# Three row norms of a graph network moved into the stages around them, and tile copies left out

## The chip, the cores and the metric

The kernel runs as one program on one core of a Trainium2 chip. TensorE is called PE here, VectorE DVE, ScalarE ACT, GpSimd POOL, and SyncE SP, which issues DMAs. The metric is the device time of one execution in microseconds (us).

## What is computed

Two layers over 3125 nodes of 256 values and 100000 edges. Before each part the node rows are normalized; the change touches the last three of these four norms.

```python
xn = _layernorm(x, axis=-1)
x = x + _L0_gnn_ref(xn, edge_index, ...) + _L0_mix_ref(xn[None], ...)[0]
x = x + _L0_ffn_ref(_layernorm(x, axis=-1)[None], ...)[0]        # n1, ahead of route
xn = _layernorm(x, axis=-1)                                      # n2, ahead of batch_norm
x = x + _L1_gnn_ref(xn, src, dst, ...) + _L1_mix_ref(xn[None], ...)[0]
x = x + _L1_ffn_ref(_layernorm(x, axis=-1)[None], ...)[0]        # n3, ahead of last_ffn
```

`_layernorm` is `(x - m) / sqrt(v + eps)` over a row. `_L0_ffn_ref` is a mixture of 16 experts in which each node takes its best two. `_L1_gnn_ref` begins with a batch norm, that is, with the mean and variance of each of the 256 columns over all nodes:

```python
mean = jnp.mean(feat, axis=0)
var = jnp.var(feat, axis=0)
h = (feat - mean) * jax.lax.rsqrt(var + EPS) * gamma + beta
feat_in, feat_out = h @ W_in + b_in, h @ W_out + b_out
```

`_L1_ffn_ref` is a feed-forward layer (256 to 1024 to 256) whose result is added for the better half of the nodes alone.

## The kernel before

The nodes stand in 25 tiles (`NT`) of 128 rows by 256 columns, the last with 53 rows. Two strips hold all tiles in SBUF for the whole program: `RES`, the running sum x, and `XN`, its normalized rows. The program is a row of stages, called one after the other in `run`. Each stage is a block with one instruction stream for each engine, a barrier at its end, and a second small block in which POOL clears the stage's semaphores; an engine that is done early waits at the barrier. Within a stage engines hand tiles to each other by semaphores. `steps(eng, count, unroll, lag, step)` writes the loop over tiles out in code, `tile(i, u, k, ...)` gives the tile that a step handles k steps late, and `need` is a wait that is left out for values of zero or less. `Fori` is a loop on the engine itself. `drain` lets an engine's pipeline run empty, so that the next instruction can read what the one before wrote.

The stages that matter here, in their order:
- `project`: PE transposes the rows of `XN` and multiplies them; DVE copies each row tile into `p_rows` (L795) for PE and does the rest of the arithmetic.
- `att_rows`, `att_nodes`, `att_out`: the edge softmax; att_out adds its normalized result to `RES` in a `Fori` loop (L1266 to L1270).
- `norm_rows("n1")`: DVE runs `bn_stats` over 25 tiles of `RES` (L1724), finishes mean and deviation in `finish_stats` with ACT's square root, and writes `XN` (L1731).
- `route`: clears the expert table `xs_tab` in DRAM; copies each row tile into `r_rows` (L1788), PE transposes it and makes 16 logits, DVE adds them up (`r_LG`, L1792) and works out the two experts and their `SLOT`. Then POOL copies a tile's rows and slots (L1907, L1908), waits for both copies, and scatters the rows into `xs_tab` by two indirect DMAs (L1912).
- `experts`: PE's matmuls for 64 expert tiles.
- `combine`: POOL copies a tile's two slots (L2061), waits, and gathers two result tiles by indirect DMAs (L2065); DVE adds them to `RES` with their gates (L2075).
- `norm_rows("n2")`.
- `batch_norm`: PE sums `XN` over the nodes (L2173, L2175); DVE takes the mean off and squares (L2127, L2129), PE sums the squares (L2184), ACT takes the root (L2157); in a last loop DVE scales (L2140), adds beta into `b_rows` (L2143) and copies the tile back into `HB` (L2145), PE transposes and multiplies (L2198, L2199, L2206), DVE writes `FIO` (L2150).
- `pair_sums`, `gates`: sums over edges, then the gated update, which writes `RES` last (L2391).
- `norm_rows("n3")`, then `last_ffn`: SP loads weights, ACT copies row tiles (`f_rows`, L2555), PE transposes them (L2582) and ACT copies the result to SBUF (L2558), in five groups of five tiles; DVE meanwhile works out which nodes are in the better half.

`place_pairs(pool, count)` (L724) writes into POOL's stream that many of 800 indirect DMAs that build a table of node pairs (L735), each of which waits for the landing of an earlier one. They are spread over the stages in which POOL has time, with 40 in project, 34 in att_out, 23 and 2 in route, 105 in experts and the last 25 in batch_norm.

Of the kernel before, what the change touches and what calls it, by code (L numbers as in the profile page):

```python
# [230 lines left out]
class Kernel:  # L231
# [520 lines left out]
    def project(self):  # L752
# [3 lines left out]
        s_row, s_tr, s_tt, s_mm = (self.sem(f"p_{x}") for x in ("row", "tr", "tt", "mm"))  # L756
        s_kv, s_vq = self.sem("p_kv"), self.sem("p_vq")
        s_out = [self.sem(f"p_out{i}") for i in range(2)]
        with ExitStack() as c:
            W, bias, q01 = self.pW, self.pbias, self.q01  # L760
            row = self.sb(c, "p_rows", [P, 2, D])
# [6 lines left out]
            with nc.Block() as block:  # L768
# [17 lines left out]
                def _(dve):  # L786
# [39 lines left out]
                def _(pe):  # L826
                    def step(i, u):
                        on, t, r = tile(i, u, 0, NU, NT)
                        if on:
                            pe.wait_ge(s_row, t + 1)  # L830
                            need(pe, s_tt, t - 1)
                            pe.transpose(pt[r % 2][:, 0, :], row[:, r % 2, 0:P], self.identf[:, :])
                            pe.transpose(pt[r % 2][:, 1, :], row[:, r % 2, P:], self.identf[:, :]).then_inc(s_tr, 1)
# [353 lines left out]
    def att_out(self):  # L1187
# [6 lines left out]
        with ExitStack() as c:  # L1194
# [10 lines left out]
            with nc.Block() as block:  # L1205
# [23 lines left out]
                def _(dve):  # L1229
# [35 lines left out]
                    with dve.Fori(0, NT) as t:  # L1265
                        dve.tensor_scalar(ACC[:, at(t), 0:D], ACC[:, at(t), 0:D], mean[:, at(t)], rstd[:, at(t)], ALU.subtract, ALU.mult)  # L1266
                        dve.drain()
                        dve.tensor_tensor(ACC[:, at(t), 0:D], ACC[:, at(t), 0:D], vec[:, 1, :], ALU.mult)
                        dve.drain()
                        dve.tensor_tensor(RES[:, at(t), :], RES[:, at(t), :], ACC[:, at(t), 0:D], ALU.add)  # L1270
# [442 lines left out]
    def norm_rows(self, which):  # L1713
        nc, XN, RES = self.nc, self.XN, self.RES
        s_st, s_sd = self.sem(which + "_st"), self.sem(which + "_sd")
        with ExitStack() as c:
            st = self.sb(c, which + "_stats", [P, NT, 6])
            mean, rstd = self.sb(c, which + "_mean", [P, NT]), self.sb(c, which + "_rstd", [P, NT])
            with nc.Block() as block:

                @block.vector
                def _(dve):
                    with dve.Fori(0, NT) as t:
                        dve.bn_stats(st[:, at(t), :], RES[:, at(t), :])  # L1724
                    dve.drain()
                    self.finish_stats(dve, st, mean[:, :], rstd[:, :], NT).then_inc(s_st, 1)
                    dve.wait_ge(s_sd, 1)
                    dve.reciprocal(rstd[:, :], rstd[:, :])
                    dve.drain()
                    with dve.Fori(0, NT) as t:  # L1730
                        dve.tensor_scalar(XN[:, at(t), :], RES[:, at(t), :], mean[:, at(t)], rstd[:, at(t)], ALU.subtract, ALU.mult)  # L1731

                @block.scalar
                def _(act):
                    act.wait_ge(s_st, 1)
                    act.activation(rstd[:, :], rstd[:, :], ACT.Sqrt, bias=self.eps[:, :]).then_inc(s_sd, 1)


    def route(self, ctx, xs_tab):
# [7 lines left out]
        s_in, s_row, s_tr, s_tt, s_mm, s_lg, s_d, s_e, s_oh, s_pf, s_z, s_slot, s_cp, s_turn = (n(f"r_{x}") for x in (  # L1747
            "in", "row", "tr", "tt", "mm", "lg", "d", "e", "oh", "pf", "z", "slot", "cp", "turn"))
        s_sc = self.soft_sems("r_sc", NU)
        with ExitStack() as c:  # L1750
# [17 lines left out]
            with nc.Block() as block:  # L1768
# [10 lines left out]
                def _(dve):  # L1779
# [920 lines left out]
```

## Time and profile before

The kernel takes 6200.64 us, the median of three runs (6189.42 to 6203.54). The profiled execution took 6198.15 us; the span of its records is 6196.3 us. Over the span PE is busy for 72%, DVE 57%, POOL 54% and ACT 29%, and the granted clock of PE is 0.85 of full speed in the mean.

The stretches of the stages that the change touches, in us from the span's start, with the busy time of each engine. The clock is the one granted to PE, in parts of 2.4 GHz: 0.50 is its lower level of 1.2 GHz.

| stretch | stage | PE | DVE | ACT | POOL | clock |
|---|---|---|---|---|---|---|
| 1943 to 2047 | project | 77.17 | 84.12 | 15.55 | 80.28 | 0.96 |
| 3979 to 4007 | n1 | 0 | 22.28 | 0.32 | 0 | 0.50 |
| 4007 to 4180 | route | 33.00 | 33.77 | 11.11 | 113.30 | 0.50 |
| 4575 to 4662 | combine | 0 | 24.23 | 0.28 | 53.44 | 0.50 |
| 4662 to 4690 | n2 | 0 | 22.47 | 1.32 | 0 | 0.50 |
| 4690 to 4788 | batch_norm | 84.62 | 68.85 | 10.09 | 51.23 | 0.94 |
| 5680 to 5912 | gates | 228.63 | 63.20 | 29.60 | 0 | 0.98 |
| 5912 to 5940 | n3 | 0 | 22.47 | 1.60 | 0 | 0.52 |
| 5940 to 6197 | last_ffn | 214.33 | 133.72 | 69.14 | 0 | 0.90 |

A busy time near a stretch's length names the engine that sets the pace there. Where all are well below it, the engines wait for each other or for transfers.

### The profile page before, as it was taken

The numbers are of one execution on the slowest core, as the hardware profiler recorded it, in microseconds if no ns is written. First come the engines' busy times: TensorE is split into PE (matmuls) and PEld (weight loads), VectorE is DVE, ScalarE is ACT, GpSimd is POOL, SyncE is SP. The second block draws the span as 40 slices with busy tenths as digits, with TensorE's granted clock in tenths as the row PEclk, the third lists the DMA queues.
The fourth block names the chain that finished last, engine by engine and source line by source line (L and its number), as shares of the span: only waits on it lengthen the run. The fifth ranks groups of instructions, "written<-read, shape, count | busy, mean of one in ns | idle before, by whom it ended". The sixth has DMA issues, their size and how long they took to land. (4 is left out here: it accounts for less than half of the span.)

```text
span 6196.3 us, 70481 instructions
## 1 busy us (share of the span) xinstructions
PE 4437.4 (72%) x20233; PEld 3121.9 (50%) x20233; DVE 3539.2 (57%) x7038; ACT 1797.3 (29%) x5528; POOL 3338.5 (54%) x2377
## 2 busy tenths in 40 slices
PE   3579778788797566666766365319955799998978
PEld 3347456566464344444444232205532677776445
DVE  8375574664724788888888576611126344443255
ACT  0133232332331466666666000002210112211122
POOL 0011488686787777777777665665553444441000
PEclk9879889999899788788788567559977999999989
DMA  6999421412312677777772333229962555453000
GB/s 210 297 334 335 136 21 6 100 2 42 59 2 39 175 222 212 216 208 202 199 197 71 70 101 109 44 55 313 309 175 63 212 208 197 187 210 103 1 25 21
DMA packets 776171, 881.42 MB, mean 142 GB/s; under 512 B 392349, under 2 KB 645312, under 8 KB 771496
## 3 DMA queue, kind: packets, MB, share of 16 engines
q1 hardware_dynamic: 348392, 633.65, 30.9%
q0 software_dynamic: 417328, 235.13, 18.8%
q10 hardware_dynamic: 10128, 8.79, 0.4%
q8 instruction: 146, 2.39, 0.2%
q14 instruction: 177, 1.45, 0.1%
HBM read 682.29 MB, written 240.09 MB: 149 GB/s over the span
## 5 line engine op out<-in xcount | busy, mean ns | idle before, releaser
L735 POOL DMA_INDIRECT pairs<-REC,FARC x800 | 1682.9, 2104 | 933.5 <-DMA pairs<-REC,FARC 549.4
L913 POOL DMA_INDIRECT a_KV<-kv_tab,KEYS x600 | 605.8, 1010 | 185.4 <-issue 172.6
L1015 PE MATMUL a_pa<-a_VW,identf 128*128 128x260 f32 x1920 | 652.7, 498 | 7.4 <-ACT a_VW L977 7.4
L1015 PEld LDWEIGHTS a_pa<-a_VW,identf 128*128 128x128 f32 x1920 | 450.1, 246 | 105.7 <-ACT a_VW L977 9.3
L1003 PE MATMUL a_pq<-QS,a_ohT 128*128 x720 | 159.3, 337 | 455.7 <-DVE a_otT L931 437.3
L2284 DVE TENSOR_TENSOR AIN<-AIN,w_pin 128x512 f32<-128x512 f32 (+1 forms) x325 | 216.6, 666 | 423.7 <-PE w_pin L2323 417.8
L977 ACT ACTIVATE a_VW<-a_KV,a_VW 128x64 f32<-128x64 f32 x1800 | 446.2, 334 | 4.9
L913 POOL DMA_INDIRECT XN<-kv_tab,KEYS x360 | 364.2, 1012 | 109.7 <-issue 100.9
L1701 PE MATMUL m_bank<-m_QK,m_VX 128*128 128x320 f32 x1280 | 360.5, 441 | 3.6 <-ACT m_QK L1591 3.6
L1003 PEld LDWEIGHTS a_pq<-QS,a_ohT 128*128 128x128 bf16 x720 | 78.3, 109 | 560.7 <-issue 538.8
L1692 PE MATMUL m_bank<-m_VX,m_QK 128*128 128x256 f32 x1600 | 357.2, 384 | 2.5 <-ACT m_QK L1597 2.5
L1692 PEld LDWEIGHTS m_bank<-m_VX,m_QK 128*128 128x128 f32 x1600 | 306.5, 193 | 46.5 <-ACT m_QK L1597 4.5
L2331 PE MATMUL w_pout<-FIO,w_tT 128*128 128x256 f32 x1250 | 320.9, 381 | 9.2 <-ACT w_tT L2299 9.2
L2268 POOL TENSOR_TENSOR RES<-RES,REC 128x1600 f32<-128x1600 f32 x52 | 185.0, 3574 | 252.7 <-DMA REC<-pairs 252.5
L1183 PE MATMUL n_pt<-n_AR,n_oh 128*128 128x260 f32 x480 | 207.4, 573 | 143.9 <-POOL n_AR L1072 75.5
L953 DVE TENSOR_TENSOR a_t<-a_t,a_pq 128x1024 f32<-128x1024 f32 x240 | 293.0, 1221 | 22.8 <-issue 0.9
L956 DVE TENSOR_REDUCE a_S<-a_t 128x16 f32<-128x1024 f32 x240 | 292.9, 1220 | 22.5 <-issue 0.9
L1701 PEld LDWEIGHTS m_bank<-m_QK,m_VX 128*128 128x128 f32 x1280 | 246.7, 194 | 104.9 <-issue 6.3
L1972 DVE TENSOR_TENSOR e_hid<-e_sl,e_ph 128x512 f32<-128x512 f32 x64 | 44.0, 688 | 433.8 <-ACT e_sl L1993 433.8
L1597 ACT ACTIVATE m_QK<-m_bank,cols 128x320 f32<-128x320 f32 x320 | 168.8, 527 | 423.6 <-PE m_bank L1701 423.6
L2268 POOL TENSOR_TENSOR HB<-HB,REC 128x1600 f32<-128x1600 f32 x48 | 171.1, 3583 | 216.9 <-DMA REC<-pairs 216.9
L2299 ACT ACTIVATE w_tT<-w_pt 128x256 f32<-128x256 f32 (+1 forms) x325 | 119.0, 374 | 568.4 <-PE w_pt L2319 568.4
(564 smaller groups left out, 9482.4 us busy)
## 6 DMA issues: line engine op xcount, KB each, us to landing
pairs<-ZERO SPq DMA_DIRECT2D x32, 5000.0 KB, 42.1
e_W<-in_L_ffn_w SPq DMA_DIRECT2D x192, 512.0 KB, 5.6
REC<-pairs SPq DMA_DIRECT2D x100, 800.0 KB, 6.8
RES<-pairs SPq DMA_DIRECT2D x13, 3200.0 KB, 10.2
HB<-pairs SPq DMA_DIRECT2D x12, 3200.0 KB, 10.4
m_crow<-cell_tab SPq DMA_DIRECT2D x75, 488.3 KB
row_tab<-a_arow SPq DMA_DIRECT2D x240, 130.0 KB, 3.7
n_AR<-row_tab SPq DMA_DIRECT2D x30, 1040.0 KB, 5.4
```

The source lines that it names most:

```text
L735: pool.indirect_dma_start(self.pairs[half], bass.IndirectOffsetOnAxis(self.FARC[:, i:i + 1].bitcast(I32), 0), self.REC[:, i, 0:4].bitcast( ...
L913: pool.indirect_dma_start(KV[t % UB][:, j, :], None, self.kv_tab, bass.IndirectOffsetOnAxis(self.SIDX[:, t * ROW + j:t * ROW + j + 1], 0), ...
L953: dve.tensor_tensor(t1[:, :, :], t1[:, :, :], pq[b][:, 0:D].unsqueeze(1).to_broadcast([P, ROW, D]), ALU.mult).then_inc(s_k, 1)
L956: dve.tensor_reduce(S[:, b, 0:ROW, :], x4, AX.X, ALU.add)
L977: last = act.activation(VW[:, b, j, h, 0:HD], KV[r][:, j, D + h * HD:D + (h + 1) * HD], ACT.Copy, scale=VW[:, b, j, h, HD:])
L1003: pe.matmul(pq[b][:, 0:D], ohT[:, h, g, :], QS[:, at(k), j, :], start=j == 0, stop=j == 2)
L1015: last = pe.matmul(sums[b], self.identf[:, :], VW[:, b, e, :, :], start=e == 0, stop=e == ROW - 1)
L1692: last = pe.matmul(py[j % 2], G[:, f, j * P:(j + 1) * P], W2[:, f, :], start=f == 0, stop=f == FC - 1)
L1701: last = pe.matmul(ub(g, x), W1[:, ch, x // 2 * P:(x // 2 + 1) * P], hT[:, ch, x % 2 * GH:(x % 2 + 1) * GH], start=ch == 0, stop=ch == 1)
L2268: pool.tensor_tensor(strips[b][:, cols], strips[b][:, cols], self.PART[:, q % 2, :], ALU.add).then_inc(s_sum, 1)
L2284: dve.tensor_tensor(AIN[:, 2 * g:2 * g + k, :], AIN[:, 2 * g:2 * g + k, :], pin[(b + g) % 2][:, 0:k, :], ALU.add).then_inc(s_add, 1)
L2331: last = pe.matmul(pout, tT[:, 1 - r, d % 2, :], FIO[:, d, 1, :], start=d == 0, stop=d == NT - 1)
```

## The change

`norm_rows` is no stage any more. A small strip `rst` keeps the statistics of every tile. They are made where `RES` gets its last term: in att_out's last loop, which is written out with four operations in flight and one drain for each step, in combine behind each tile, and in gates one tile late. What is left of the norm (finish, square root, 25 normalizations) opens the next stage on DVE, and PE there waits for each tile of `XN` by a semaphore, `s_xn`.

The row copies are left out: PE reads `XN` (in batch_norm `HB`) itself, and POOL's indirect DMAs take rows and offsets out of `XN` and `SLOT`. In batch_norm ACT does the squares, beta is added in place, the wait for six loads moves behind the centring loop, and the last loop is written out with its steps staggered. In route the logits' addition has no lag.

```diff
-                    with dve.Fori(0, NT) as t:
-                        dve.tensor_scalar(ACC[:, at(t), 0:D], ACC[:, at(t), 0:D], mean[:, at(t)], rstd[:, at(t)], ALU.subtract, ALU.mult)
...
+                    for i in range(NT + 3):
...
+                        if 0 <= i - 3:
+                            dve.bn_stats(self.rst[:, i - 3, :], RES[:, i - 3, :])
                         dve.drain()
...
+    def norm_rows(self, dve, mean, rstd, s_st, s_sd, s_xn):
+
+        self.finish_stats(dve, self.rst, mean, rstd, NT).then_inc(s_st, 1)
+        dve.wait_ge(s_sd, 1)
+        dve.reciprocal(rstd, rstd)
+        dve.drain()
+        for t in range(NT):
+            dve.tensor_scalar(self.XN[:, t, :], self.RES[:, t, :], mean[:, t:t + 1], rstd[:, t:t + 1], ALU.subtract, ALU.mult).then_inc(s_xn, 1)
...
                     dve.memset(xt[:, :], 0.0)
+                    self.norm_rows(dve, mean[:, :], rstd[:, :], s_st, s_sd, s_xn)
                     dve.wait_ge(s_in, 32)
...
-                            pe.wait_ge(s_row, t + 1)
+                            pe.wait_ge(s_xn, t + 1)
                             need(pe, s_tt, t - 1)
-                            pe.transpose(pt[b][:, 0, :], row[:, b, 0:P], self.identf[:, :])
+                            pe.transpose(pt[b][:, 0, :], XN[:, t, 0:P], self.identf[:, :])
...
-                            pool.tensor_copy(srow[:, r, :], XN[:, at(t), :]).then_inc(s_cp, 1)
-                            pool.tensor_copy(sidx[:, r, :], SLOT[:, at(t), :].squeeze(1)).then_inc(s_cp, 1)
-                            pool.wait_ge(s_cp, t * 2 + 2)
                             for j in range(2):
                                 pool.sem_inc(s_turn, 1)
-                                pool.indirect_dma_start(xs_tab, bass.IndirectOffsetOnAxis(sidx[0:rows, r, j:j + 1], 0), srow[0:rows, r, :], None).then_inc(s_sc[r], 16)
+                                pool.indirect_dma_start(xs_tab, bass.IndirectOffsetOnAxis(SLOT[0:rows, t, j:j + 1], 0), XN[0:rows, t, :], None).then_inc(s_sc[r], 16)
...
-                            pool.tensor_copy(idx[:, r, :], SLOT[:, at(t), :].squeeze(1)).then_inc(s_cp, 1)
-                            pool.wait_ge(s_cp, t + 1)
...
+                            dve.bn_stats(self.rst[:, t, :], RES[:, t, :])
...
-                    dve.wait_ge(s_in, 96)
+                    self.norm_rows(dve, rmean[:, :], rstd[:, :], s_st, s_rt, s_xn)
                     dve.wait_ge(s_sum, 1)
...
+                    for t in range(NT):
+                        dve.tensor_tensor(HB[:, t, :], XN[:, t, :], mean[:, :], ALU.subtract).then_inc(s_cen, 1)
+                    dve.wait_ge(s_in, 96)
...
+                    for i in range(NT + 4):
+                        if i < NT:
+                            dve.tensor_tensor(HB[:, i, :], HB[:, i, :], var[:, :], ALU.mult)
+                        if 0 <= i - 1 < NT:
+                            dve.tensor_tensor(HB[:, i - 1, :], HB[:, i - 1, :], vec[:, 1, :], ALU.add).then_inc(s_row, 1)
+                        if 0 <= i - 4:
+                            dve.wait_ge(s_mm, i - 3)
+                            dve.tensor_tensor(FIO[:, i - 4, :, :], pf[i % 2][:, :].rearrange("p (j d) -> p j d", j=2), bias[:, :, :], ALU.add).then_inc(s_f, 1)
+                        dve.drain()
...
+                    for t in range(NT):
+                        act.wait_ge(s_cen, t + 1)
+                        need(act, s_sq, t - 1)
+                        act.activation(sq[:, t % 2, :], HB[:, t, :], ACT.Square).then_inc(s_sqr, 1)
...
+                            if e:
+                                dve.bn_stats(self.rst[:, e - 1, :], RES[:, e - 1, :])
...
-                                    act.activation(row[:, j % 2, :], XN[:, at(g * GT + j), :], ACT.Copy).then_inc(s_row, 1)
```

Where it moves instructions is seen at three places. First DVE's rows from n1 into route, of the kernel before (a row is a line, an operation with its tiles, and its shape; the branches begin a block or a loop):

```order
L1724 BN_STATS n_stats<-RES 128x6
...
L1728 RECIPROCAL n_rstd<-n_rstd 128x25
...
L1731 TENSOR_SCALAR XN<-RES,n_mean,n_rstd 128x256
...
L1780 MEMSET r_zero 128x2048
L1781 MEMSET r_xt 1x64
L1788 COPY r_rows<-XN 128x256 x3
L1792 TENSOR_TENSOR r_LG<-r_pl,r_gb 128x16
```

and of the change, from the end of att_out:

```order
L1267 BN_STATS rst<-RES 128x6 x2
L1199 UNCONDITIONAL_BRANCH
L1765 UNCONDITIONAL_BRANCH
L1767 MEMSET r_zero 128x2048
L1768 MEMSET r_xt 1x64
L307 TENSOR_TENSOR r_mean<-rst 128x25
...
L1715 RECIPROCAL r_rstd<-r_rstd 128x25
L1718 TENSOR_SCALAR XN<-RES,r_mean,r_rstd 128x256 x25
L1776 TENSOR_TENSOR r_LG<-r_pl,r_gb 128x16 x25
```

The statistics now stand in the stage before the branch, and all 25 normalizations stand between the memsets and the first logit. Second, POOL's rows in route, of the kernel before, where the three rows of a tile repeat 25 times:

```order
L1896 UNCONDITIONAL_BRANCH
L735 DMA pairs<-REC,FARC 10340000x2 x23
L1907 COPY r_srow<-XN 128x256
L1908 COPY r_sidx<-SLOT 128x2
L1912 DMA xs_tab<-r_srow,r_sidx 8192x256 x2
```

and of the change:

```order
L1882 UNCONDITIONAL_BRANCH
L735 DMA pairs<-REC,FARC 10340000x2 x23
L1895 DMA xs_tab<-XN,SLOT 8192x256 x50
L735 DMA pairs<-REC,FARC 10340000x2 x2
L1755 UNCONDITIONAL_BRANCH
```

The pair scatters stand where they stood, and the 50 row scatters follow each other without a copy; combine's 50 gathers do the same. Third, DVE's rows at the start of batch_norm, of the kernel before, where the last two rows repeat for 25 tiles:

```order
L1719 UNCONDITIONAL_BRANCH
L2116 UNCONDITIONAL_BRANCH
L2120 TENSOR_SCALAR b_mean<-b_psum 128x256
L2127 TENSOR_TENSOR HB<-XN,b_mean 128x256
L2129 TENSOR_TENSOR b_sq<-HB 128x256
```

and of the change, from the end of the norm into the last loop:

```order
L1718 TENSOR_SCALAR XN<-RES,b_rmean,b_rstd 128x256 x25
L2103 TENSOR_SCALAR b_mean<-b_psum 128x256
L2106 TENSOR_TENSOR HB<-XN,b_mean 128x256 x25
L2109 RECIPROCAL b_var<-b_var 128x256
L2111 TENSOR_TENSOR b_var<-b_var,b_vec 128x256
L2115 TENSOR_TENSOR HB<-HB,b_var 128x256 x2
L2117 TENSOR_TENSOR HB<-HB,b_vec 128x256
```

The squares have left DVE, the normalization has come in ahead of the mean, and the last loop starts with two tiles before PE's result is asked for.

## Rows read from the trace of the kernel before

**Rows 1.** Timeline (start, duration, engine, line): POOL and DVE about n1.
```profile
3972.30 2.00 POOL L735 DMA_INDIRECT pairs<-REC,FARC  x1 [0.30 <-issue]
...
3978.81 12.24 DVE L1724 BATCH_NORM_STATS2 n_stats<-RES  x25 [13.91 <-PEq L258]
...
3993.67 12.84 DVE L1731 TENSOR_SCALAR XN<-RES,n_mean,n_rstd  x25 [0.38 <-issue]
4007.64 1.76 DVE L1780 MEMSET r_zero<- 128x2048 f32 x1 [1.14 <-PEq L258]
```

**Rows 2.** Timeline of ACT, DVE and POOL in route.
```profile
4014.55 0.38 ACT L1866 ACTIVATE r_rowT<-r_pt 128x256 f32<-128x256 f32 x1 [0.79 <-PE r_pt L1882]
...
4040.72 0.17 DVE L1792 TENSOR_TENSOR r_LG<-r_pl,r_gb 128x16 f32<-128x16 f32 x1 [0.68 <-PE r_pl L1889]
...
4068.32 0.35 DVE L1855 CAST SLOT<-r_sf 128x25 int32<-128x25 f32 x1
...
4075.91 2.01 POOL L735 DMA_INDIRECT pairs<-REC,FARC  x1 [0.30 <-issue]
...
4167.27 1.56 POOL L1912 DMA_INDIRECT xs_tab<-r_srow,r_sidx  x1 [0.30 <-issue]
```

**Rows 3.** Grouped line: route's scatters; durations (min/median/max) of att_rows' gathers.
```profile
L1912 POOL DMA_INDIRECT xs_tab<-r_srow,r_sidx x50 | 50.1, 1001 | 27.7 <-POOL r_sidx L1908 20.0 <-issue 7.6
...
L913 POOL DMA_INDIRECT a_KV<-kv_tab,KEYS x600: 994/998/1244, 2049.9 to 3397.3; - x150
```

**Rows 4.** Combine: POOL's grouped lines; DVE's timeline behind it.
```profile
L2065 POOL DMA_INDIRECT c_Y<-ys_tab,c_idx x50 | 48.6, 972 | 27.4 <-POOL c_idx L2061 19.7 <-issue 7.6
L2061 POOL COPY c_idx<-SLOT 128x2 int32<-128x2 int32 x25 | 4.8, 193 | 18.1 <-ACTq L2052 18.0
...
4662.04 1.92 DVE L1724 BATCH_NORM_STATS2 n_stats<-RES  x4 [2.02 <-PEq L258]
```

**Rows 5.** Timeline of PE and DVE in batch_norm.
```profile
4690.39 1.19 PE L2175 MATMUL b_psum<-XN,ones 128*128 128x256 f32 x2 [119.05 <-PEq L258]
...
4703.92 0.42 DVE L2120 TENSOR_SCALAR b_mean<-b_psum 128x256 f32<-128x256 f32 x1 [14.20 <-PE b_psum L2175]
...
4726.12 0.70 PE L2184 MATMUL b_pvar<-b_sq,ones 53*128 53x256 f32 x2 [0.18 <-DVE b_sq L2129]
...
4729.78 0.43 DVE L2140 TENSOR_TENSOR HB<-HB,b_var 128x256 f32<-128x256 f32 x1
...
4736.04 1.88 PE L2206 MATMUL b_pf<-b_W,b_rowT 128*128 128x512 f32 x4
...
4782.58 3.60 PE L2206 MATMUL b_pf<-b_W,b_rowT 128*128 128x512 f32 x8
```

**Rows 6.** Timeline from gates to last_ffn; grouped line of PE's transposes there.
```profile
5910.13 0.42 DVE L2388 TENSOR_TENSOR RES<-RES,g_gate 128x256 f32<-128x256 f32 x1
5910.47 0.42 DVE L2389 TENSOR_TENSOR HB<-HB,g_gate 128x256 f32<-128x256 f32 x1
5910.98 0.43 DVE L2391 TENSOR_TENSOR RES<-RES,HB 128x256 f32<-128x256 f32 x1
...
5940.81 0.37 SPq L2469 DMA_DIRECT2D f_W<-in_L_ffn_w  x1
...
5949.57 0.72 ACT L2555 ACTIVATE f_rows<-XN 128x256 f32<-128x256 f32 x2 [22.47 <-DMA f_brow<-in_L_ffn_b]
...
5950.13 0.44 PE L2582 MATMUL f_pt<-identf,f_rows 128*128 128x128 f32 x1 [41.23 <-ACT f_rows L2555]
...
L2582 PE MATMUL f_pt<-identf,f_rows 128*128 128x128 f32 x25 | 8.8, 355 | 48.7 <-ACT f_rows L2555 48.2
```

**Rows 7.** Project: timeline at its end; durations of the row copies.
```profile
2038.80 2.00 POOL L735 DMA_INDIRECT pairs<-REC,FARC  x1 [0.30 <-issue]
...
2045.66 0.42 DVE L327 TENSOR_TENSOR QS<-p_qf,QS 128x256 bf16<-128x256 f32 x1
...
L795 DVE COPY p_rows<-XN x25: 280/289/733, 1945.8 to 2035.9; 128x256 f32<-128x256 f32 x25
```

More of the change, by code:

```diff
@@ L755, in project @@
         s_q = self.sem("p_q")
-        s_row, s_tr, s_tt, s_mm = (self.sem(f"p_{x}") for x in ("row", "tr", "tt", "mm"))
+        s_tr, s_tt, s_mm = (self.sem(f"p_{x}") for x in ("tr", "tt", "mm"))
         s_kv, s_vq = self.sem("p_kv"), self.sem("p_vq")
@@ L1711, in _, with root @@
                             pool.sem_clear(S[x])
[L1713 to L1736, printed above, removed]
+    def norm_rows(self, dve, mean, rstd, s_st, s_sd, s_xn):
[5 more added lines that the diff above has]
+            dve.tensor_scalar(self.XN[:, t, :], self.RES[:, t, :], mean[:, t:t + 1], rstd[:, t:t + 1], ALU.subtract, ALU.mult).then_inc(s_xn, 1)
+    def root(self, act, rstd, s_st, s_sd):
+        act.wait_ge(s_st, 1)
+        act.activation(rstd, rstd, ACT.Sqrt, bias=self.eps[:, :]).then_inc(s_sd, 1)
     def route(self, ctx, xs_tab):
@@ L1753, in route @@
             gw, gb = sb("gw", [P, 2, NX]), sb("gb", [P, NX])
-            row, rowT = sb("rows", [P, 2, D]), sb("rowT", [P, 2, 2, P])
+            rowT = sb("rowT", [P, 2, 2, P])
+            mean, rstd = sb("mean", [P, NT]), sb("rstd", [P, NT])
             LG, TMP, FIRST = sb("LG", [P, NT, NX]), sb("TMP", [P, NT, NX]), sb("FIRST", [P, NT, NX])
@@ L1860, in _ @@
                 def _(act):
+                    self.root(act, rstd[:, :], s_st, s_sd)
                     def step(i, u):
@@ L2085, in batch_norm @@
         n = self.sem
-        s_in, s_sum, s_mean, s_sq, s_var, s_sd, s_row, s_tr, s_tt, s_mm, s_f = (n(f"b_{x}") for x in (
-            "in", "sum", "mean", "sq", "var", "sd", "row", "tr", "tt", "mm", "f"))
+        s_in, s_st, s_rt, s_xn, s_sum, s_cen, s_sqr, s_sq, s_var, s_sd, s_row, s_tr, s_tt, s_mm, s_f = (n(f"b_{x}") for x in (
+            "in", "st", "rt", "xn", "sum", "cen", "sqr", "sq", "var", "sd", "row", "tr", "tt", "mm", "f"))
         s_park = n("b_park")
@@ L2093, in batch_norm @@
             mean, var, sq = sb("mean", [P, D]), sb("var", [P, D]), sb("sq", [P, 2, D])
-            row, rowT = sb("rows", [P, 2, D]), sb("rowT", [P, 2, 2, P])
+            rowT = sb("rowT", [P, 2, 2, P])
+            rmean, rstd = sb("rmean", [P, NT]), sb("rstd", [P, NT])
             pt = [pb(f"pt{b}", [P, 2, P]) for b in range(2)]
@@ L2168, in _ @@
                 def _(pe):
-                    for t in (0, NT - 1):
-                        if t:
-                            with pe.Fori(1, NT - 1) as i:
-                                pe.matmul(psum[:, :], self.ones[:, :], XN[:, at(i), :], start=False, stop=False)
-                        rows = slice(0, TAIL if t else P)
+                    for t in range(NT):
+                        rows = slice(0, TAIL if t == NT - 1 else P)
+                        pe.wait_ge(s_xn, t + 1)
                         last = pe.matmul(psum[:, :], self.ones[rows, :], XN[rows, t, :], start=t == 0, stop=t == NT - 1)
@@ L2447, in last_ffn @@
         n = self.sem
-        s_in, s_row, s_tr, s_tt, s_u, s_gel, s_y, s_yr, s_res, s_out = (n(f"f_{x}") for x in ("in", "row", "tr", "tt", "u", "gel", "y", "yr", "res", "out"))
+        s_nst, s_nsd, s_xn = (n(f"f_{x}") for x in ("nst", "nsd", "xn"))
+        s_in, s_tr, s_tt, s_u, s_gel, s_y, s_yr, s_res, s_out = (n(f"f_{x}") for x in ("in", "tr", "tt", "u", "gel", "y", "yr", "res", "out"))
         s_wr, s_w, s_st, s_ld, s_gm, s_gt, s_g1, s_gb, s_cd, s_pf = (n(f"k_{x}") for x in ("wr", "w", "st", "ld", "gm", "gt", "g1", "gb", "cd", "pf"))
@@ L2453, in last_ffn @@
             W1, W2, bf, brow = sb("W1", [P, 2, FF]), sb("W2", [P, FC, D]), sb("bf", [P, FC]), sb("brow", [1, D])
-            row, hT, G1 = sb("rows", [P, 2, D]), sb("hT", [P, 2, GT * P]), sb("G1", [P, FC, GT * P])
+            mean, rstd = sb("mean", [P, NT]), sb("rstd", [P, NT])
+            hT, G1 = sb("hT", [P, 2, GT * P]), sb("G1", [P, FC, GT * P])
             Y, WSEL = sb("Y", [P, NT, D]), sb("WSEL", [P, NT])
@@ L2545, in _ @@
                 def _(act):
+                    self.root(act, rstd[:, :], s_nst, s_nsd)
                     act.wait_ge(s_in, 64)
```

93 lines of the change are left out of this document (30 added, 63 removed).

## The prediction

> **What bounds the kernel now.** I read the page first (PE busy 72% of the span, DVE 57%, POOL 54%): no engine bounds the whole, so each stage has its own limit and a saving counts only where it shortens the engine that ends its stage. Then I read the stage windows (the table above), and in each stage that the diff touches the timeline of the engine that ends it, and last the lines grouped by cost.
>
> The first row norm, n1, is a pure gap for TensorE and POOL: POOL's last pair scatter of att_out ends at 3974.30, DVE's statistics begin at 3978.81, the normalization ends at 4006.51, and route begins at 4007.64 [rows 1]. n2 and n3 look the same in the table, 28 us each with no PE. In route, POOL ends the stage: it issues 23 pair scatters until 4077.92, while DVE had the slots ready at 4068.67, and then 50 row scatters until 4168.83 [rows 2]. Combine is POOL's too: 50 gathers, each second one behind a copy of two indices and a wait [rows 4]. Batch_norm is a chain of PE, DVE, PE, DVE, and then a loop at 2.0 us a tile that PE sets [rows 5]. Last_ffn is PE's, after a wait for weights [rows 6].
>
> **The norm stages.** *n1.* The stage lasts 4007.64 - 3978.81 = 28.8 us [rows 1] and is gone. Its statistics go into att_out, behind POOL: DVE's loop there ends at 3978.81 - 13.91 = 3964.90, some 9 us before POOL's last pair [rows 1], and a fourth operation for each tile, of at most 12.24 / 25 = 0.49 us [rows 1], is paid by a loop whose drains are now shared by four tiles. If that cover were gone it would cost up to 12.2. The finish (3991.05 to 3993.67, 2.6 us) and the 25 normalizations go into route, ahead of the logits on DVE. An unrolled DVE operation on 256 columns follows the one before after 0.34 us (5910.13 and 5910.47 [rows 6]), so the strip takes 25 x 0.34 = 8.5. After two memsets of 1.9 us the first logit can be added at about 13.0. From there PE's pace counts: a row transpose comes to ACT every 0.38 + 0.79 = 1.17 us [rows 2], two tiles are ahead, so the last logit is at 13.0 + 1.2 + 22 x 1.17 = 39.9. From the last logit to the slots DVE needs 4068.67 - 4040.89 = 27.8 [rows 2]: slots at 67.7 after the stage's start. POOL's pairs end at 4077.92 - 4007.64 = 70.3. POOL keeps the end by 2.6 us, and n1's gain is the whole **28.8**. At the other bound the normalizations keep n1's 12.84 us [rows 1] and the slots are 1.7 us late.
>
> *n2.* From the end of the combine (4660.02) to PE's last matmul of batch_norm (4786.18) is 126.2 us [rows 4, 5]. After: one stage boundary 2.0 [rows 4], finish 2.6, the first normalization 0.4, then PE's 25 sums behind the normalizations at their own low pace, 4703.92 - 4690.39 = 13.5 [rows 5] (0.54 a tile, slower than DVE's 0.34, so DVE is hidden). The mean, the first centring and ACT's first square: 0.4 + 0.1 + 0.9. The squares' sums by PE at the same 0.54: 13.5, where DVE's centring and squares together set 4726.82 - 4704.34 = 22.5 [rows 5], and 0.2 until ACT sees them. The root, the reciprocal and the product with gamma: 4729.78 - 4726.82 = 3.0 [rows 5]. The last loop: from the second tile's matmuls (4736.04) to the end at 4786.18 PE has no gap worth naming [rows 5], so 50.1 stays, and DVE's shorter work buys only the start: 4736.04 - 4729.78 = 6.3 now, about 5 when two tiles need no copy back and fewer drains. Sum 2.0 + 2.6 + 0.4 + 13.5 + 1.4 + 13.7 + 3.0 + 5.0 + 50.1 = 91.7. Gain **34.5**. ACT takes the 25 squares at about 0.4 us each (0.38 for a tile of that size [rows 2]) and is otherwise idle there, so they are covered by PE's 0.54; if ACT came to 0.6 with its waits it would cost 25 x 0.06 = 1.5. The wait for six loads moves behind the centring, where they have long landed.
>
> *n3.* Gates' last write ends at 5911.41, and PE's first transpose of last_ffn starts at 5950.13, 38.7 later [rows 6]. After: 0.5 for the last statistics (the other 24 lie in DVE's waits: it is busy for 63 of gates' 232 us), 1.6 for the boundary, and then not the norm (2.6 + 0.4) but the weights: SP starts at 5940.81 and ACT goes on at 5949.57 with the bias row's landing, 8.8 [rows 6]. 38.7 - 10.9 = **27.8**. The normalizations on DVE, some 12 us with the finish, run while PE works at first tiles; DVE's own chain, which comes later by them, has room: it is busy for 134 of last_ffn's 257 us.
>
> **The tile copies.** *Route.* From 4077.92 to 4168.83 is 90.9. A scatter's issue is 1.00 us (50.1 / 50) with 0.30 to the next [rows 3]: 50 x 1.00 + 50 x 0.30 = 65.1. Gain **25.8**. That such issues can follow each other that closely without a copy is seen in the 600 gathers into a_KV in att_rows, 0.998 each in the median [rows 3].
> *Combine.* Gone are the copies (4.8) and the wait for them, 19.7, in whose place an issue gap of 25 x 0.30 = 7.5 comes: 17.0. One statistics operation behind the last tile costs 0.4 on the end: **16.6**; the other 24 lie in DVE's waits for gathers (it is busy for 24 of 87 us).
> *Project.* The copies are 25 of at least 0.28 us on DVE, 7 or more, but POOL's last pair ends at 2040.80 and DVE's last operation at 2046.08 [rows 7], so at most 5.3 can come. Behind DVE a boundary takes 4007.64 - 4006.51 = 1.1, behind POOL's pairs 3978.81 - 3974.30 = 4.5 [rows 1]. The stage would so be shorter by 5.3 + 1.1 - 4.5 = 1.9 to 5.3, and I take **2.7**, near the first, because POOL will be last.
> *Last_ffn.* PE sits 48.2 us before transposes for copied rows, 41.2 of it the start [rows 6]; the other 7.0 is the hand-over of five tiles in each of five groups. Part comes back as a wait for PSUM banks that ACT empties: **6.0**, between 3 and 7.
>
> **Sum.** 28.8 + 34.5 + 27.8 + 25.8 + 16.6 + 2.7 + 6.0 = 142.2. The profiled execution took 6198.15 (span 6196.3 and 1.9 around it), 2.5 below the median of the three, so the forecast is 6198.15 - 142.2 = 6056.
>
> **A rule against the trace.** Project's row copies run beside POOL's pair issues. Half of them take no more than 0.289 us, close to the least, 0.280, but the longest takes 0.733 [rows 7]. So DVE and POOL do get into each other's way, by 0.45 us at worst. The moved normalizations stand beside POOL's pairs in route and in batch_norm, where in n1 and n2 POOL was idle.
> The Trainium skill, page "SBUF — State Buffer", section "SBUF: two separate sides", says that DVE in certain fast modes and GpSimd hold one port pair for a whole instruction while the other waits in full. By that rule, with every normalization delayed by one pair issue, the sum would be the third case below; the rows of L795 agree that it happens, but to a part of the operations only.
>
> **The rivals.**
> *Forecast: 6056.* Chance 0.68.
> *Landing paces POOL.* Without copies between them the 100 scatters and gathers would run into a limit of the queue, and each pair of issues would keep its old time. For it: the pair scatters on the same queue follow each other only every 2.3 us [rows 2], and no row shows a row scatter that close behind another for long. Against: the L913 gathers. It takes back 25.8 + 16.6: 6098. Chance 0.10.
> *DVE and POOL block each other.* Each normalization in route and batch_norm later by up to 0.45: 25 x 0.45 = 11.3 in route less the 2.6 of slack is 8.7, and in batch_norm 0.34 + 0.45 = 0.79 a tile against PE's 0.54, 6.3 more: 6056 + 15 = 6071. For it the 0.73 maximum, against it the median of 0.289, which says that most go undisturbed. Chance 0.13.
> *A larger gain.* PE comes to last_ffn after a gap of 11 us instead of 39, and the transposes there, 0.44 us at the start against 0.355 in the mean of 25 [rows 6], could run at the faster pace from the start, so too the first matmuls of batch_norm and route: 10 to 20 us more, about 6041. Chance 0.07.
> *Slower.* The issues now read their rows and offsets out of the wide strips XN and SLOT instead of two small compact tiles. If that made a descriptor pass slower, POOL would pay 100 times. It decides from 142.2 / 100 = 1.4 us more for each issue, that is 2.4 instead of 1.00. At twice the price, 3.0 an issue, it would be 6056 + 200 = 6256. Against it: the L913 gathers take their offsets from KEYS, a strip too, and write into strips, at 0.998. Chance 0.02.
>
> **How the numbers follow.** A measurement tells about 0.2%, 12 us, from no change; all cases but the last stand further below 6198 than that, faster 0.96, and the rest is shared between no change (several of these together) and slower. The range takes in the first, the third and most of the fourth case, and reaches up towards the second by the part of POOL's waits that may come back: 6036 to 6090, with 0.10 + 0.02 above it and some 0.05 below.
>
> **What the profile after would show.** No window of 28 us without PE between att_out and route, combine and batch_norm, gates and last_ffn; the row scatters 1.3 us apart and the stage's scatter part near 65 us; the gathers of combine likewise; the slots before POOL's 23rd pair ends; PE's sums in batch_norm from about 5 us after the combine; in last_ffn ACT still waiting for the bias row. I would be wrong if the issues came over 1.7 us apart, if normalizations in route took 0.7 us each, or if batch_norm's squares on ACT were slower than PE's sums.

## The result and the profile after

The changed kernel takes 6052.43 us in the median of eight runs (6038.87 to 6067.53), the kernel before 6198.79 us in eight (6189.42 to 6210.98). The ratio is 0.9762, with a 95% interval of 0.9749 to 0.9776: 146 us less. The forecast was 6056. The profiled execution took 6047.98 us, its span is 6046.3, 150 less than before, where the sum had 142.2.

Each stage that the change touches can be read from one or two rows of either trace, as a length between two events:

| stretch | forecast gain | before | after | gain |
|---|---|---|---|---|
| project, first pair to next stage's first load | 2.7 | 101.0 | 99.8 | 1.2 |
| att_out's last pair to route's first memset | 28.8 | 33.3 | 4.7 | 28.6 |
| route, last of 23 pairs to last row scatter | 25.8 | 90.9 | 64.9 | 26.0 |
| combine, POOL's first instruction to DVE's last | 16.6 | 84.2 | 67.0 | 17.2 |
| combine's end to batch_norm's last matmul | 34.5 | 126.2 | 92.5 | 33.7 |
| gates' last write (of RES) to last_ffn's first product | 27.8 | 42.8 | 14.2 | 28.6 |
| last_ffn, first product to the last group's last (first layer) | 6.0 | 195.1 | 183.3 | 11.8 |
| sum | 142.2 | | | 147.1 |

The other 2.9 us of the span's difference lie outside these stretches.

The timeline of DVE and POOL from att_out into route, after (start, duration, engine, line):

```profile
3952.32 0.92 DVE L1267 BATCH_NORM_STATS2 rst<-RES 128x6 f32<-128x256 f32 x2
...
3966.09 2.00 POOL L735 DMA_INDIRECT pairs<-REC,FARC  x1 [0.30 <-issue]
3972.80 1.76 DVE L1767 MEMSET r_zero<- 128x2048 f32 x1 [19.56 <-PEq L258]
3973.06 2.00 POOL L735 DMA_INDIRECT pairs<-REC,FARC  x1 [4.97 <-POOLq L258]
...
3976.73 9.04 DVE L1718 TENSOR_SCALAR XN<-RES,r_mean,r_rstd 128x256 f32<-128x256 f32 x25
...
4012.54 0.17 DVE L1776 TENSOR_TENSOR r_LG<-r_pl,r_gb 128x16 f32<-128x16 f32 x1 [0.68 <-PE r_pl L1875]
...
4040.06 0.18 DVE L1839 CAST SLOT<-r_sf 128x25 int32<-128x25 f32 x1
...
4040.36 2.01 POOL L735 DMA_INDIRECT pairs<-REC,FARC  x1 [0.30 <-DVEq L1840]
4042.67 1.02 POOL L1895 DMA_INDIRECT xs_tab<-XN,SLOT  x1 [0.30 <-issue]
4044.00 0.99 POOL L1895 DMA_INDIRECT xs_tab<-XN,SLOT  x1 [0.30 <-issue]
...
4105.74 1.56 POOL L1895 DMA_INDIRECT xs_tab<-XN,SLOT  x1 [0.30 <-issue]
```

Of the 33.3 us that [rows 1] has between POOL's last pair and route's first memset, the boundary's 4.7 are left. DVE's statistics end at 3953.2, 14.9 us ahead of POOL, so they cost nothing. In route the slots are there 67.4 us after the first memset and the 23rd pair ends 69.6 after it (forecast 67.7 and 70.3): POOL still ends this part, by 2.1 us. Then the row scatters, all but the last, follow each other every 1.27 to 1.33 us, against 3.58 for each two of the kernel before.

Combine and batch_norm, after:

```profile
4514.11 1.04 POOL L2046 DMA_INDIRECT c_Y<-ys_tab,SLOT  x1 [15.88 <-PEq L2035]
...
4576.31 0.95 POOL L2046 DMA_INDIRECT c_Y<-ys_tab,SLOT  x1 [0.30 <-issue]
...
4580.72 0.43 DVE L2060 BATCH_NORM_STATS2 rst<-RES 128x6 f32<-128x256 f32 x1
...
4584.59 9.30 DVE L1718 TENSOR_SCALAR XN<-RES,b_rmean,b_rstd 128x256 f32<-128x256 f32 x25
...
4585.24 13.75 PE L2147 MATMUL b_psum<-XN,ones 128*128 128x256 f32 x50 [76.31 <-DVE XN L1718]
4600.45 17.00 PE L2156 MATMUL b_pvar<-b_sq,ones 128*128 128x256 f32 x50 [1.46 <-ACT b_sq L2129]
...
4604.27 0.89 ACT L2129 ACTIVATE b_sq<-HB 128x256 f32<-128x256 f32 x2 [0.37 <-PE b_pvar L2156]
...
4670.07 3.60 PE L2178 MATMUL b_pf<-b_W,b_rowT 128*128 128x512 f32 x8
```

PE's sums run behind the normalizations (13.75 us for 25 tiles, forecast 13.5). The sums of squares take 17.0 us where 13.5 were forecast: ACT makes two squares in 0.89 us and then waits 0.37 for PE (the ring has two tiles), 1.26 us for two, 0.63 a tile and not 0.54. That makes some 2.4 us of the 3.5. The rest is PE's clock, which was granted at 0.53 over the first four tiles: in a1, a4 and b1 below, where the same code is granted 1.00 from its start, it takes 15.9 us. Why the clock differs there, behind the same stop of 1.46 us between the two sums, is not shown. Yet the whole stretch has only 0.8 us less gain than the sum, because the first column sum comes 4.1 us after the combine where 5.0 were forecast, and what follows the product with gamma takes 53.2 us where 55.1 were; the last loop runs at 1.94 us a tile now, against 2.0.

Last_ffn, after; the first two rows are gates' last write of `RES` and its last statistics:

```profile
5799.77 0.42 DVE L2365 TENSOR_TENSOR RES<-RES,HB 128x256 f32<-128x256 f32 x1
5800.27 0.43 DVE L2367 BATCH_NORM_STATS2 rst<-RES 128x6 f32<-128x256 f32 x1
...
5801.89 0.37 SPq L2447 DMA_DIRECT2D f_W<-in_L_ffn_w  x1
...
5804.20 8.17 DVE L1718 TENSOR_SCALAR XN<-RES,f_mean,f_rstd 128x256 f32<-128x256 f32 x25
...
5810.75 0.48 PE L2559 MATMUL f_pt<-identf,XN 128*128 128x128 f32 x1 [13.39 <-DVE XN L1718]
...
5836.52 0.69 PE L2567 MATMUL f_py<-f_brow,ones 1*128 1x256 f32 x2
5837.14 3.72 PE L2569 MATMUL f_py<-f_W,f_G 128*128 128x256 f32 x16
```

PE starts 10.6 us after that write, where [rows 6] had 38.7. The row names the normalization as what PE waited for, but the first of 25 normalized tiles was there by 5804.6 and PE started 6 us later: the wait named is not the one that ended last. The weights are the other candidate.

### The profile page after: what moved, and what is told of

It is laid out like the page before. It is cut to its first block and busy times, and to the rows that moved or that the text cites. A ratio compares the mean times of both kernels' runs of the same rounds, so it can differ in the third digit from the quotient of the medians.

```text
span 6046.3 us, 69323 instructions
## 1 busy us (share of the span) xinstructions
PE 4417.2 (73%) x20233; PEld 3127.0 (52%) x20233; DVE 3481.4 (58%) x6938; ACT 1798.4 (30%) x5528; POOL 3319.9 (55%) x2302
```

## The experiments

Whole times of this kernel vary by some 0.2% from run to run, and the kernel before took 6164 us on one chip and 6198 on another. A stretch that no edit touches, att_nodes to att_out, alone took between 383.8 and 395.4 us in the thirteen traces. So single terms are read from stage lengths, and the ratios say whether the total agrees. Where no edit touches them, most of these lengths repeat within about 1 us; those of project and att_out differ by up to 2.4 us and batch_norm's by 3. The lengths, in us, from the start of one event to the start of the other (the first memset of route stands for its start; gates' end is its last operation that reads a gate; "groups" is last_ffn from the first product of the first layer to the last; the kernels are named below):

| stretch | before | after | a1 | a2 | a3 | a4 | b1 | b2 | c0 | c1 | c2 | c3 | d1 |
|---|---|---|---|---|---|---|---|---|---|---|---|---|---|
| att_out start to route start | 182.5 | 156.4 | 154.7 | 156.0 | 154.1 | 154.1 | 186.1 | 154.5 | 155.1 | 143.7 | 142.7 | 144.6 | 154.1 |
| route start to first row scatter | 71.7 | 69.9 | 70.9 | 70.9 | 69.9 | 69.9 | 71.0 | 69.9 | 71.1 | 70.0 | 66.7 | 66.7 | 67.0 |
| first to last row scatter | 88.0 | 63.0 | 88.1 | 72.3 | 63.1 | 63.0 | 63.1 | 63.2 | 63.2 | 63.1 | 63.2 | 63.1 | 63.1 |
| first to last gather | 78.9 | 62.2 | 78.7 | 65.2 | 62.1 | 62.0 | 61.8 | 61.9 | 62.1 | 62.0 | 62.1 | 61.7 | 61.8 |
| last gather to first column sum | 34.7 | 8.9 | 9.2 | 9.0 | 8.9 | 9.0 | 34.2 | 8.9 | 8.9 | 8.9 | 9.0 | 8.9 | 8.8 |
| first column sum to last matmul of batch_norm | 95.2 | 87.9 | 86.4 | 86.7 | 87.9 | 86.1 | 86.1 | 91.3 | 88.2 | 86.5 | 86.7 | 85.7 | 85.1 |
| gates' end to first product | 43.7 | 15.1 | 15.2 | 15.3 | 16.1 | 15.1 | 42.8 | 14.5 | 15.2 | 15.2 | 15.3 | 9.1 | 15.2 |
| groups | 195.1 | 183.3 | 183.2 | 183.1 | 195.2 | 187.8 | 182.9 | 183.6 | 183.3 | 183.1 | 183.3 | 182.7 | 183.1 |

### a1: POOL's copies put back

```diff
                             need(pool, s_sc[r], i * 32)
+                            pool.tensor_copy(srow[:, r, :], XN[:, at(t), :]).then_inc(s_cp, 1)
+                            pool.tensor_copy(sidx[:, r, :], SLOT[:, at(t), :].squeeze(1)).then_inc(s_cp, 1)
+                            pool.wait_ge(s_cp, t * 2 + 2)
...
+                            pool.tensor_copy(idx[:, r, :], SLOT[:, at(t), :].squeeze(1)).then_inc(s_cp, 1)
+                            pool.wait_ge(s_cp, t + 1)
```

> The changed kernel with one part undone: POOL again copies rows and slots in route and slots in combine, and waits for the copies. If the copies and their wait set POOL's pace, as the prediction has it, the scatter part of route goes back from 65 to 91 us and combine from 67 to 84: 43 us more than the changed kernel, about 6095 us. If a limit of the queue set the pace, or the gain of these two stages came from elsewhere, the time stays within 10 us of the changed kernel's 6052.

Its ratio to the kernel before is 0.9829 (0.9801 to 0.9856), 6057.18 us against 6164.12, where the change alone has 0.9762: 0.0067 x 6164 = 41 us. The change's 0.9762 comes from another chip and a1's interval is 34 us wide, so the stage lengths decide. In the trace the scatters take 25.1 us longer and the gathers 16.5, 41.6 together. The two terms, 42.4, are POOL's copies and the wait for them.

### a2: the same copies, one tile ahead

```diff
+                            def copy(k):
+                                need(pool, s_sc[k % NU], k // NU * 32)
+                                pool.tensor_copy(srow[:, k % NU, :], XN[:, at(k), :]).then_inc(s_cp, 1)
+                                pool.tensor_copy(sidx[:, k % NU, :], SLOT[:, at(k), :].squeeze(1)).then_inc(s_cp, 1)
+                            if t == 0:
+                                copy(0)
+                            if t + 1 < NT:
+                                copy(t + 1)
+                            pool.wait_ge(s_cp, t * 2 + 2)
```

> As the run before, but each tile's copies are issued one tile ahead, so that they have ended when POOL comes to the wait. If the wait for a copy just issued is the larger part, only the copies' own time comes back, 25 x 0.53 in route and 25 x 0.19 in combine, 18 us, about 6070 us. If the copies themselves cost it, all 43 us come back, about 6095.

The ratio is 0.9765 (0.9737 to 0.9794), not to be told from the change. The grouped lines of POOL in route show why, first a1's and then a2's:

```profile
L1900 POOL DMA_INDIRECT xs_tab<-r_srow,r_sidx x50 | 50.1, 1002 | 27.6 <-POOL r_sidx L1896 20.0 <-issue 7.6
L1895 POOL COPY r_srow<-XN 128x256 f32<-128x256 f32 x25 | 10.9, 438 | 0.1
L1896 POOL COPY r_sidx<-SLOT 128x2 int32<-128x2 int32 x25 | 5.4, 215 | 0.0
```

```profile
L1905 POOL DMA_INDIRECT xs_tab<-r_srow,r_sidx x50 | 50.1, 1002 | 12.0 <-issue 7.9 <-POOL r_sidx L1897 4.1
L1896 POOL COPY r_srow<-XN 128x256 f32<-128x256 f32 x24 | 10.5, 440 | 0.1
L1897 POOL COPY r_sidx<-SLOT 128x2 int32<-128x2 int32 x25 | 5.6, 248 | 0.0
```

The copies are the same and as long, and the wait for them falls from 20.0 to 4.1 us. In stage lengths the copies now cost 9.3 us in route and 3.0 in combine, 12.3 of the 41.6. Seven tenths of the two terms were the time POOL waited for its own copy just issued; the expected 18 were too many, since a copy and what is left of its wait stand where the issue gap of 0.30 us was.

### a3 and a4: the copies of last_ffn, and a gap without them

In a3 ACT copies rows again:

```diff
+                                    act.wait_ge(s_xn, g * GT + j + 1)
+                                    act.activation(row[:, j % 2, :], XN[:, at(g * GT + j), :], ACT.Copy).then_inc(s_row, 1)
...
-                                pe.wait_ge(s_xn, t + 1)
+                                pe.wait_ge(s_row, t + 1)
```

> The changed kernel with ACT's row copies in last_ffn put back, nothing else. By the prediction's term, the hand-over alone, the five groups take 6 us more, about 6058 us. By the rival reading of the trace after, in which PE also fell to its lower clock in the gap before a group's second half, they take about 12 us more, about 6064, and the first group of 16 matmuls behind some of the gaps takes 5.4 us or more in place of 3.7.

In a4 PE alone is held back:

```diff
                                 t = g * GT + j
+                                need(pe, s_gel, g * (2 * FC))
                                 pe.wait_ge(s_xn, t + 1)
```

> No copies, but PE may transpose the next group of last_ffn only when ACT's last activation of the group before has ended, which makes a gap of about 1.1 us ahead of four groups. If only the hand-over counts, 4 x 1.1 = 4.4 us more than the changed kernel, about 6057 us, and every set of 16 matmuls at 3.72 us. If the gap itself lets PE's clock fall, some sets behind it take 5.4 us and the time is up to 11 us longer, about 6063.

The ratios are 0.9773 (0.9749 to 0.9797) and 0.9751 (0.9728 to 0.9774), both within the interval of the change. The groups decide: 195.2 and 187.8 us against 183.3. a3 gives back the whole 11.8. PE's timeline between two groups, in a3:

```profile
5807.24 0.33 PE L2565 MATMUL f_pt<-identf,f_rows 128*128 128x128 f32 x1 [0.92 <-ACT f_rows L2538]
...
5810.67 5.41 PE L2575 MATMUL f_py<-f_W,f_G 128*128 128x256 f32 x16
5816.01 0.69 PE L2573 MATMUL f_py<-f_brow,ones 1*128 1x256 f32 x2
5816.63 3.72 PE L2575 MATMUL f_py<-f_W,f_G 128*128 128x256 f32 x16
```

and its windows (the length, then PE, PEld, DVE, ACT and POOL busy, PE's clock, and what DMA did) over the transposes, the slow set and what follows:

```profile
5807.10:5810.60 3.50, 2.54 (x12) 1.31 (x12) 2.28 (x7) 2.96 (x10) 0.00 (x0) 1.00 0.00 0
5810.70:5815.90 5.20, 5.20 (x17) 4.10 (x16) 3.37 (x10) 0.00 (x0) 0.00 (x0) 0.67 0.00 0
5816.70:5832.00 15.30, 15.30 (x67) 11.94 (x67) 8.90 (x25) 1.15 (x3) 0.00 (x0) 1.00 0.07 2
```

The set right behind the transposes is granted 0.67 of 2.4 GHz in the mean, so part of it ran at the lower level, 1.2 GHz; the sets after it run at 1.00. Three of a3's four hand-overs are followed by such a set (5.41, 5.41 and 6.76 us, with 0.29 more in front of the last one's), as in the kernel before (5.41, 5.41, 6.69); after the change all 25 sets take 3.72, as they do in the nine other traces that have neither a3's copies nor a4's wait. The three cost 1.69 + 1.69 + 3.04 + 0.29 = 6.7 of the 11.9. From the last product of a group to the first matmul behind the transposes it takes 3.72 us in a3 and 2.30 in the change, four times 1.42 or 5.7 us for the hand-over itself. (The first group of products is 0.5 us shorter in a3.) So both readings hold: about half is the hand-over and half PE's clock.

In a4 this way takes 3.0 us, with gaps of 0.62, 0.41 and 0.29 us between transposes where the change has 0.55 and 0.29, and one of the four hand-overs is followed by a set of 5.15. Its 4.5 us are 2.8 of hand-over and 1.6 of clock, so the clock can fall without any copy. A gap of 0.62 us alone isn't what does it: each trace has one, without transposes, ahead of the last group's second half, and the set behind it takes 3.72. Which of the hand-overs lose the clock isn't settled by these rows.

### b1: the three norms as stages again

The statistics are taken out of att_out, combine and gates, and the old stage, whose lines are those of before, is called in three places, with every copy left out:

```diff
-                    self.norm_rows(dve, mean[:, :], rstd[:, :], s_st, s_sd, s_xn)
...
-                            pe.wait_ge(s_xn, t + 1)
...
+        self.stage(self.norm_stage, "n1")
         with ExitStack() as moe:
             self.stage(self.route, moe, xs_tab)
```

> The changed kernel with the three norms put back as stages of their own, statistics and all, while every tile copy stays out. If the terms of the prediction add up, n1 costs 28.6 us again, n2 about 27 and n3 about 28: 83 us more than the changed kernel, about 0.989 of the kernel before. If the moved work costs something where it now stands (normalizations beside POOL's pairs, PE's waits for each tile), less comes back, 60 us or so.

The ratio is 0.9897 (0.9880 to 0.9913), 0.0135 above the change, 83 us. By stage: 29.7 before route, 1.1 in its first part, 25.3 ahead of batch_norm less 1.8 in it, and 27.7 ahead of last_ffn: 82. With a1's 41.6 and a3's 11.9 that makes 135.5 of the 147.1, and what is left is project and batch_norm's own loops. The terms add up, and the moved work costs next to nothing in its new places.

### b2: the squares on DVE

```diff
+                        need(dve, s_sq, t - 1)
+                        dve.tensor_tensor(HB[:, t, :], XN[:, t, :], mean[:, :], ALU.subtract)
+                        dve.drain()
+                        dve.tensor_tensor(sq[:, t % 2, :], HB[:, t, :], HB[:, t, :], ALU.mult).then_inc(s_sqr, 1)
```

> The changed kernel with batch_norm's squares put back on DVE, one behind each centring. By the prediction's terms the stretch from the mean to the variance takes 22.5 us again where PE's 17 us set it: 5 us more than the changed kernel. If PE's own pace sets it either way, nothing changes.

From the mean's row to the reciprocal's it takes 23.9 us (4577.63 to 4601.58) and in the change 19.1 (4599.02 to 4618.15): 4.8 more, as expected; the other traces with the change's code have 18.0 to 19.1. The stage as a whole is 3.4 longer, since the column sums and the last loop are 0.4 and 0.9 shorter in this trace. The ratio, 0.9757 (0.9737 to 0.9776), can't show so little.

### d1: no pairs beside the normalizations

```diff
-                    self.place_pairs(pool, 23)
+                    self.place_pairs(pool, 0)
```

> The changed kernel with none of the 23 pair scatters ahead of route's row scatters; they go to batch_norm, which grows by about 23 x 2.3 = 53 us less its 22 us of room. It is a look at route alone. If pairs and normalizations get into each other's way, route's strip of 25 normalizations takes 8.2 us (as in last_ffn, where POOL is idle) in place of 9.0, and none of them over 0.45 us. The row scatters should start as soon as slots are ready and the table is cleared, at about 67 us after the stage's start in place of 69.9: the 23 pairs in route then cost 3 us, and their DVE neighbours under 1.

The list of durations (min/median/max) of the normalizations, d1's and then that of the change:

```profile
L1718 DVE TENSOR_SCALAR XN<-RES,r_mean,r_rstd x25: 406/408/414, 3965.9 to 3973.6; 128x256 f32<-128x256 f32 x25
L1718 DVE TENSOR_SCALAR XN<-RES,b_rmean,b_rstd x25: 394/403/834, 4567.8 to 4576.7; 128x256 f32<-128x256 f32 x25
```

```profile
L1718 DVE TENSOR_SCALAR XN<-RES,r_mean,r_rstd x25: 395/403/848, 3976.7 to 3985.4; 128x256 f32<-128x256 f32 x25
L1718 DVE TENSOR_SCALAR XN<-RES,b_rmean,b_rstd x25: 394/403/834, 4584.6 to 4593.5; 128x256 f32<-128x256 f32 x25
```

With POOL idle in route the longest takes 0.414 us and the strip 8.16; beside pairs single ones take up to 0.85 and the strip 9.04. DVE and POOL do hold each other up, by 0.9 us in 25 operations. Few of these meet an issue: only two pair issues overlap the change's strip (3975.36 and 3980.30), and the three normalizations over 0.45 us lie at them. Row scatters start 67.0 us after the first memset, as soon as the slots allow, so the 23 pairs in route cost 3 us there. (d1 is one run, of 6061 us; its row of 48 pairs in batch_norm ends 34 us behind PE's last matmul there, and so lengthens that stage.)

### c1 to c3: a version that beats both

The trace after shows three places where the engine that ends a stage could be relieved. c1 moves pairs off project and att_out, c2 also makes the first logits between the normalizations and moves two more pairs, and c3 also splits the wait for weights in last_ffn:

```diff
-                    self.place_pairs(pool, 40)
+                    self.place_pairs(pool, 38)
...
-                    self.place_pairs(pool, 34)
+                    self.place_pairs(pool, 29)
...
+                    def beside(t):
+                        if t == 8:
+                            dve.wait_ge(s_in, 32)
+                        if t >= 8 and t % 3 == 2:
+                            logit((t - 8) // 3)
...
-                    pe.wait_ge(s_in, 64)
...
+                            if g == 0:
+                                pe.wait_ge(s_in, 32)
```

They ran with a copy of the change, c0, on one chip.

> The changed kernel itself, on the chip of the three runs that follow, so that they can be compared with it. Both theories: 0.976 of the kernel before.

> The changed kernel with pair scatters moved off the two stages that POOL ends: 5 of att_out's 34 and 2 of project's 40 go to experts (2) and batch_norm (5). In the trace after POOL ends att_out 14.9 us behind DVE and project 4.7 behind it. If POOL's last pair sets these two ends, they come 5 x 2.3 and 2 x 2.3 us earlier, 16 us less than the changed kernel. If the moved pairs, which wait for landings where they go, become the last thing in batch_norm (POOL is done there 22 us ahead of PE) or experts, at most 5 us is gained.

> As the run before, and in route the first six logits stand between the normalizations, so that PE doesn't stop for DVE's strip, and 2 more of POOL's pairs there go to batch_norm. If slots and pairs both set route's end, within 2 us of each other, it comes 4.6 us earlier, some 20 us less than the changed kernel in all, less up to 2 us that the longer row of pairs may cost batch_norm. If POOL alone sets it, 4.6 too; if DVE's interleaved logits hold the normalizations up, route gains nothing.

> As the run before, and last_ffn waits at its start for the first weights alone; the second weights and their bias row have a semaphore of their own, waited for ahead of their first use. If the wait for weights sets the start of last_ffn, as the prediction has it, PE's first product there comes some 4.5 us earlier, 24 us less than the changed kernel in all. If the norm sets it, nothing is gained over the run before.

| kernel | median us | ratio to before, 95% |
|---|---|---|
| c0 | 6044.56 | 0.9745 (0.9732 to 0.9758) |
| c1 | 6038.03 | 0.9744 (0.9730 to 0.9757) |
| c2 | 6031.98 | 0.9731 (0.9714 to 0.9749) |
| c3 | 6024.39 | 0.9719 (0.9706 to 0.9732) |

c3 is 20 us faster than the change in the median; by the ratios 0.0026 x 6198 = 16 us, with intervals that just touch, so the size is loose. Stage by stage against c0, c3 has 10.5 us less from att_out's start to route, 4.4 in route's first part, 6.1 ahead of last_ffn's first product and some 3 in project, 24 together, as expected. Of c1 alone the runs show nothing that stands out of their spread (0.9744 against 0.9745), though its trace has att_out's end 11.4 us and project's some 3 us earlier; that its gain in whole runs is the full 16 us was not shown.

The weights settle what last_ffn waits for. PE's first row in a4, where nothing about its start is changed, names the bias row's load, and in c3, whose PE no longer waits for it, the start comes 6.1 us earlier:

```profile
5772.94 0.47 PE L2560 MATMUL f_pt<-identf,XN 128*128 128x128 f32 x1 [13.32 <-DMA f_brow<-in_L_ffn_b]
```

```profile
5784.30 0.48 PE L2564 MATMUL f_pt<-identf,XN 128*128 128x128 f32 x1 [7.30 <-DVE XN L1718]
```

## Why the prediction was right, and where its steps were off

*n1, the scatters, the gathers.* 28.8, 25.8 and 16.6 were forecast, 28.6, 26.0 and 17.2 came, and a1 and b1 give them back one by one. The cover was there: DVE's statistics ended 14.9 us ahead of POOL, and the slots 2.1 us ahead of the 23rd pair.

*n2 and batch_norm.* 34.5 against 33.7. "ACT takes the 25 squares at about 0.4 us each ... so they are covered by PE's 0.54" was off in size: ACT and PE hand two tiles back and forth and need 0.63 a tile, and with the slow clock of the first four tiles the sums of squares took 3.5 us more than the term had. So one of the prediction's own signs of being wrong came: the 25 squares went slower than PE's sums (17.0 against 13.75 us). b2 shows that ACT is still the better place. That the stretch came out within 0.8 us is luck: the start came 0.9 us earlier and the last loop took 1.9 less than their terms, and that hid the miss.

*n3.* 27.8 against 28.6. That weights, not the norm, set the start is shown by a4's row and c3.

*Last_ffn's copies.* The failed term: "**6.0**, between 3 and 7", and 11.8 came. The term counted the hand-over, and that part was right: 4 x 1.42 = 5.7. It left out what the hand-over did to PE's clock afterwards, 6.7 us (the first group of products, 0.6 us longer after the change, takes a little back). The rows that tell it stand in the trace of before and were not taken into the term; one of them is the first set behind the second group's transposes, where most sets take 3.72:

```profile
5977.77 5.41 PE L2592 MATMUL f_py<-f_W,f_G 128*128 128x256 f32 x16
```

"A larger gain" spoke of PE's pace too, but looked for it at the start of last_ffn, where PE still starts at 0.42 to 0.48 us a transpose, and not between the groups.

*Project.* 2.7 against 1.2, below the 1.9 to 5.3 of the term. POOL is last now, as expected: its last pair ends at 2041.46 and DVE's last operation at 2036.75. But the boundary behind it takes 2.8 us and not 4.5, and POOL's 40 pairs take 97.0 us from the first to the end of the last, where they took 94.6. The second is within what this stage varies by: from the first pair to the next load it takes 97.4 to 99.6 us in the traces whose project is that of the change, so one trace doesn't settle the term.

*The sum.* 142.2 against 147.1 in these stretches and 150 in the span. The total is near because the misses are small and partly cancel: 5.8 more in last_ffn, 1.5 less in project, and those inside batch_norm.

*The rivals.* Landing doesn't pace POOL: the issues follow each other after 1.27 us (scatters) and 1.26 (gathers) in the median, and land 2.4 and 2.8 us after they start. The Trainium skill, page "DMA: Bandwidth & Descriptors", section "Anatomy of one DMA — SWDGE (gpsimd) path", gives 2.0 us and bytes / 436e3 for one such transfer, an estimate of 2.3 us for the 128 KB of a row scatter; the 2.4 us to landing agrees, and the rows show that it is a latency that transfers share, not their distance. DVE and POOL do block each other: a normalization takes up to 0.85 us beside an issue, against 0.41 in d1. That one waits in full for the other, as the section "SBUF: two separate sides" of the Trainium skill's page "SBUF — State Buffer" says, agrees only in part: the issue beside it takes 2.15 us, and two more normalizations begin and end within it. And it happened to few operations, and PE's slower pace in batch_norm and POOL's later end in route covered what there was. Offsets read from the strips cost nothing: a scatter's issue takes 0.97 us in the median, where the copies' tiles had 0.98. (In "Slower", 3.0 an issue is three times the price, and not twice; its 200 us follow from the 3.0.)

## What to carry to other kernels

A copy on the engine that also issues the transfer cost more here in the wait for it than in itself: issue it one step ahead, or read the operand where it stands. A stage that only one engine works in is worth splitting between its neighbours, if what moves lands on engines that wait there anyway; the price is read from which of two engines ends the new stage, and by how much. And when short waits around a matmul engine go, look at the matmuls behind them too, since their clock may have been paying for the waits.

## What the runs showed of the hardware

- In the changed kernel a stage that ends with POOL's indirect transfers is followed by the next one's first instruction 2.8 us (project), 4.7 (att_out, 3968.09 to 3972.80) and 6.6 (route) later; one that DVE ends by 1.2 (combine, and gates, 5800.70 to 5801.94). What part of the longer ones is the last landing was not tried.
- A pair scatter costs POOL 2.00 us to issue and a row scatter 0.97, though the row scatter moves a whole row for each index.
- The bias row's load took SP 3.42 us to issue as the fourth load of last_ffn and 0.44 in c3, where the order of the first three is another. What makes the difference was not tried.
